# Newton's steps and the application of six layer norms, from VectorE to GpSimd

**Trace summary.** The page is one execution under the profiler, slowest core; times in us unless marked ns, Lnnn a source line. Parts: engine busy times, 40 slices in busy tenths (PEclk is TensorE's granted clock), DMA queues, the critical chain, the costliest instruction groups (busy, mean ns, idle before and its releaser), DMA issues.

```text
span 1061.8 us, 13854 instructions
## 1 busy us (share of the span) xinstructions
PE 924.0 (87%) x5276; PEld 559.2 (53%) x5276; DVE 667.7 (63%) x1204; ACT 463.9 (44%) x629; POOL 371.8 (35%) x264
## 2 busy tenths in 40 slices
PE   5998987778786899999999787689999999998876
PEld 2555643344444455554555586454555555556854
DVE  6777755565653765667655586537665676556953
ACT  5554453455432445454444343224455444443431
POOL 2242210000000464644545443006654644545420
PEclk9999886899887999999999988989999999998989
DMA  6000001003000200000000050000000000000000
GB/s 214 16 17 20 14 7 34 1 7 115 2 0 10 61 1 1 1 1 1 1 1 1 1 149 1 1 1 1 1 1 2 1 1 1 1 2 1 1 1 20
DMA packets 14301, 18.73 MB, mean 18 GB/s; under 512 B 1851, under 2 KB 11164, under 8 KB 14108
## 3 DMA queue, kind: packets, MB, share of 16 engines
q1 hardware_dynamic: 14236, 17.85, 5.6%
HBM read 14.58 MB, written 0.52 MB: 14 GB/s over the span
## 4 chain that ended last, share of the span: by engine, by line
PE 67%; DVE 22%; ACT 5%; issue 4%; POOL 1%; DVEq 0%; POOLq 0%
PE st L1016 11%; PE oacc L1032 11%; PE work L973 5%; PE work L990 4%; PE work L980 3%; PE oacc L1053 3%; PE oacc L1271 3%; PE work L1294 3%; DVE mneg L1667 2%; DVE mneg L1722 2%; PE oacc L1283 2%; DVE peak L1601 2%; PE work L1304 2%; PE oacc L1123 2%; PE work L1137 2%
## 5 line engine op out<-in xcount | busy, mean ns | idle before, releaser
L1722 DVE TENSOR_REDUCE mneg<-work 128x2 f32<-128x1024 f32 x128 | 156.0, 1222 | 99.5 <-PE work L990 99.3
L1398 ACT ACTIVATE probs<-st 128x1024 f32<-128x1024 f32 x128 | 131.1, 1024 | 97.1 <-PE st L1016 97.0
L897 POOL TENSOR_TENSOR psum<-psum,probs 128x1024 f32<-128x1024 f32 x64 | 151.1, 2360 | 63.6 <-ACT probs L1398 59.5
L897 POOL TENSOR_TENSOR psum<-probs 128x1024 f32<-128x1024 f32 x32 | 76.3, 2385 | 203.8 <-ACT probs L1398 203.8
L1032 PE MATMUL oacc<-probs,v 128*64 128x512 f32 x512 | 137.4, 615 | 0.0
L908 POOL TENSOR_TENSOR x_res<-x_res,rows 128x512 f32<-128x512 f32 x20 | 25.8, 1291 | 197.2 <-DVE z L1563 190.8
L1718 DVE TENSOR_TENSOR lo<-work,hi 128x1024 fp32r<-128x1024 f32 x32 | 39.2, 1225 | 73.0 <-ACT hi L1467 72.9
L1667 DVE TENSOR_REDUCE mneg<-work 128x8 f32<-128x616 f32 (+4 forms) x55 | 50.9, 943 | 32.5 <-PE work L1207 21.5
L990 PE MATMUL work<-hi 64*128 64x512 f32 x256 | 65.0, 503 | 7.2 <-DVE lo L1718 5.2
L973 PE MATMUL work<-hT,wa 128*128 128x512 f32 x128 | 65.2, 632 | 0.6 <-DVE rden L1592 0.2
L1016 PE MATMUL st<-hi 64*128 64x512 f32 x256 | 59.8, 459 | 4.0 <-ACT probs L1398 3.7
(11 more groups left out here) (226 smaller groups left out, 1922.9 us busy)
## 6 DMA issues: line engine op xcount, KB each, us to landing
kp<-k SPq DMA_DIRECT2D x32, 64.0 KB, 2.0
wa<-wts_in SPq DMA_DIRECT2D x2, 832.0 KB, 6.4
wb<-wts_in SPq DMA_DIRECT2D x1, 1344.0 KB, 11.6
rows<-rows_in SPq DMA_DIRECT2D x1, 896.0 KB, 6.6
w_l3m<-wts_in SPq DMA_DIRECT2D x1, 768.0 KB, 4.6
w_l2m<-wts_in SPq DMA_DIRECT2D x1, 768.0 KB, 4.2
ks<-k SPq DMA_DIRECT2D x32, 19.5 KB, 1.8
x_res<-x_in SPq DMA_DIRECT2D x2, 256.0 KB, 4.1
```

The source lines that it names most:

```text
L897: pool.tensor_tensor(total, one, probs2[:, u], ALU.add).then_inc(pair_added, 1)
L1398: act.activation(probs2[:, u], st[:, :, :], ACT.Exp, scale=HB ** -0.5).then_inc(st2_taken, 1)
L1722: dve.tensor_reduce(mneg[:, u, 0:HB + 1:HB], w[:, :, :], AX.X, ALU.max, negate=True).then_inc(work_free[it.slot], 1)
```

**Timings so far.**

- time, median of 3 runs: 1058.4 us
- the profiled execution: its time: 1063.48 us
- its span: 1061.8 us
- mean granted TensorE clock: 0.937
- PE busy: 924.0 us (87%)
- VectorE (DVE) busy: 667.7 us (63%)
- ScalarE (ACT) busy: 463.9 us (44%)
- GpSimd (POOL) busy: 371.8 us (35%)
- chain that ended last: PE 67%, DVE 22%, ACT 5%, issue 4%, POOL 1%

**Task.**

```python
def _layernorm(x, g, b):
    mu = jnp.mean(x, axis=-1, keepdims=True)
    var = jnp.var(x, axis=-1, keepdims=True)
    return (x - mu) * jax.lax.rsqrt(var + EPS) * g + b

x = _attn(_layernorm(x, ln1_g, ln1_b), _layernorm(x, ln1_g, ln1_b), ...) + x    # norm 1
x = _attn(_layernorm(x, ln2_g, ln2_b), context, ...) + x                        # norm 2
h = _layernorm(x, ln3_g, ln3_b) @ ff_w1 + ff_b1                                 # norm 3
u, gate = jnp.split(h, 2, axis=-1)
x = u * jax.nn.gelu(gate, approximate=False) @ ff_w2 + ff_b2 + x
```

**Patch.** For layers 2 and 3, norm 3 of both sequences and norm 2 of b = 1 (six norms) are split between two engines. VectorE does the statistics and, right behind them in job LS, the guess (`norm_seed`, three small operations). GpSimd does the three Newton steps (four dependent operations each, where VectorE had three), the four tile applications, and then the bias row as before. New semaphores carry the guess to GpSimd and z to TensorE; the other norms stay on VectorE.

```diff
@@ -513,6 +513,19 @@
     def st_count(self, what, layer, i, u=0):
         return self.st_use[what, layer, i, u] + 1
 
+    def on_pool(self, layer, norm, b):
+        return layer > 1 and (norm == 3 or norm == 2 and b == 1)
+
+    def pool_count(self, layer, norm, b):
+        at_ = self.nth["LZ", layer, norm, b]
+        return sum(what == "LZ" and self.nth[what, la, i, u] <= at_ and self.on_pool(la, i, u) for what, la, i, u in self.jobs)
+
+    def applied(self, layer, norm, b):
+        if self.on_pool(layer, norm, b):
+            return self.pool_count(layer, norm, b)
+        at_ = self.nth["LZ", layer, norm, b]
+        return sum(what == "LZ" and self.nth[what, la, i, u] <= at_ and not self.on_pool(la, i, u) for what, la, i, u in self.jobs)
+
     def weighed(self, g):
 
         sec, s = divmod(g, QSTEPS)
@@ -713,6 +726,7 @@
         hi_done = sem("hi_done")
         deep_ready = sem("deep_ready")
         ln_done = sem("ln_done")
+        seeded, pool_vec, pool_ln_done = sem("seeded"), sem("pool_vec"), sem("pool_ln_done")
         row_added = sem("row_added")
         h_split = sem("h_split")
         st2_full = sem("st2_full")
@@ -896,10 +910,36 @@
                     one = total
                 pool.tensor_tensor(total, one, probs2[:, u], ALU.add).then_inc(pair_added, 1)
 
+            pool_steps = [0]
+
+            def link(ins):
+
+                pool_steps[0] += 1
+                ins.then_inc(pool_vec, 1)
+                pool.wait_ge(pool_vec, pool_steps[0])
+
+            def norm_root(layer, norm, b):
+                pool.wait_ge(seeded, deep.pool_count(layer, norm, b))
+                v, y, half_y, cube = var_e[:, b, :], newton[:, b, 0, :], newton[:, b, 1, :], newton[:, b, 2, :]
+                for _ in range(3):
+                    link(pool.tensor_tensor(half_y, y, y, ALU.mult))
+                    link(pool.tensor_tensor(cube, half_y, v, ALU.mult))
+                    link(pool.tensor_scalar(cube, cube, -0.5, 1.5, ALU.mult, ALU.add))
+                    link(pool.tensor_tensor(y, cube, y, ALU.mult))
+
+            def norm_apply(layer, b):
+                for t in range(b * QT, (b + 1) * QT):
+                    ins = pool.tensor_scalar(z[:, t, :], x_res[:, t, :], mv[:, t, 0:1], newton[:, b, 0, t % QT:t % QT + 1],
+                                             ALU.subtract, ALU.mult)
+                ins.then_inc(pool_ln_done, 1)
+
             def add_bias(layer, norm, b):
                 name = "l%d%s" % (layer, ("sao", "cao", "b2")[norm - 1])
                 mine = x_res[:, b * QT:(b + 1) * QT, :]
-                pool.wait_ge(ln_done, deep.count("LZ", layer, norm, b))
+                if deep.on_pool(layer, norm, b):
+                    pool.wait_ge(pool_ln_done, deep.applied(layer, norm, b))
+                else:
+                    pool.wait_ge(ln_done, deep.applied(layer, norm, b))
                 if layer == 0 and norm == 1:
                     pool.wait_ge(consts_loaded, 32)
                 if layer == 1:
@@ -923,7 +963,11 @@
             for what, layer, i, u in deep.jobs:
                 if what == "SC":
                     add_units(layer, i, u)
+                elif what == "LR" and deep.on_pool(layer, i, u):
+                    norm_root(layer, i, u)
                 elif what == "LZ":
+                    if deep.on_pool(layer, i, u):
+                        norm_apply(layer, u)
                     add_bias(layer, i, u)
                 elif what == "ON":
                     scale_pair(layer, i)
@@ -955,7 +999,7 @@
                     src, last = x_res, deep.item("OUT", 0, b)
                     pe.wait_ge(work_free[last.slot], last.free())
                 else:
-                    pe.wait_ge(ln_done, deep.count("LZ", layer, norm, b))
+                    pe.wait_ge(pool_ln_done if deep.on_pool(layer, norm, b) else ln_done, deep.applied(layer, norm, b))
                 w = open_item(it)
                 for t in range(QT):
                     mm = pe.transpose(w[:, 0, t * P:(t + 1) * P], src[:, b * QT + t, :], ident[:])
@@ -1546,12 +1590,15 @@
                     ins = dve.bn_aggr(mv[:, t, :], stats[:, t, :])
                 link(ins)
 
+            def norm_seed(b):
+                v = var_e[:, b, :]
+                link(dve.tensor_scalar(v, mv[:, b * QT:(b + 1) * QT, 1], EPS, None, ALU.add))
+                link(dve.tensor_scalar(seed[:, b, :], v.bitcast(I32), 1, None, ALU.logical_shift_right))
+                return dve.tensor_scalar(newton[:, b, 0, :].bitcast(I32), seed[:, b, :], -1.0, 1597463007.0, ALU.mult, ALU.add)
+
             def norm_root(b):
-                mine = slice(b * QT, (b + 1) * QT)
                 v, y, half_y, cube = var_e[:, b, :], newton[:, b, 0, :], newton[:, b, 1, :], newton[:, b, 2, :]
-                link(dve.tensor_scalar(v, mv[:, mine, 1], EPS, None, ALU.add))
-                link(dve.tensor_scalar(seed[:, b, :], v.bitcast(I32), 1, None, ALU.logical_shift_right))
-                link(dve.tensor_scalar(y.bitcast(I32), seed[:, b, :], -1.0, 1597463007.0, ALU.mult, ALU.add))
+                link(norm_seed(b))
                 for _ in range(3):
                     link(dve.scalar_tensor_tensor(half_y, y, -0.5, v, ALU.mult, ALU.mult))
                     link(dve.tensor_tensor(cube, half_y, y, ALU.mult))
@@ -1704,9 +1751,11 @@
                     it = deep.items.get(job)
                     if what == "LS":
                         norm_stats(layer, i, u)
-                    elif what == "LR":
+                        if deep.on_pool(layer, i, u):
+                            norm_seed(u).then_inc(seeded, 1)
+                    elif what == "LR" and not deep.on_pool(layer, i, u):
                         norm_root(u)
-                    elif what == "LZ":
+                    elif what == "LZ" and not deep.on_pool(layer, i, u):
                         norm_apply(layer, u)
                     elif what == "LNT" and i == 2 and layer > 1:
                         dst = slice(u * T, (u + 1) * T)
```

**Forecast.** No engine was taken to bound alone: VectorE's unit work and TensorE's waits for it alternate. 2 layers x (1.75 - 0.3 + 0.6) = 4.1 us more, rounded down to 1062 us, range 1057 to 1067.5.

**After the run.** Run time went up by 1.1%.

The changed kernel takes 1070.51 us (median of 4 runs, 1067.83 to 1072.19) beside 1058.02 us before on the same chip: 12.5 us more, a ratio of 1.011 with a 95% interval of 1.0083 to 1.0137 (8.8 to 14.5 us). The ratio is not simply the quotient of the medians, so a loss told by it can differ from that of the medians by some tenths of a microsecond, and where it differs by more both are given. The forecast was 1062 us, 1057 to 1067.5.

What follows compares the result with a forecast made beforehand.

Steps and rivals of the forecast that it cites:

- The direction, and that VectorE's saved time would be hidden: Whole kernel: slower by over 0.3%, chance 0.52; at norm 3, b = 0, VectorE's 2.9 us are hidden behind z.
- The application, "about 0.4 us" a tile: On GpSimd, each norm: a quarter of the 1.22 us operation plus a fixed part, four applications 1.6 us.
- The Newton steps: On GpSimd, each norm: twelve dependent operations at an estimated 0.33 us a step, so 4.0 us.
- Norm 2 of b = 1, "costs 1.75 us": The reciprocal multiplication follows norm and bias row, ends near 991.7; transposes that began at 989.97 need it: 1.75 us.
- Norm 3 of b = 0, "gives 0.3 us": z comes near 1018.4, the MLP's first matmul near 1020.3 instead of 1020.66: 0.3 us gained.
- Norm 3 of b = 1, z "still comes within": z comes within the 5.4 us of the matmuls of 1038.75, so only the guess costs, 0.6 us.
- The price of 0.6 us for the guess: Norm 3, b = 1: the guess lies ahead of the gated product that releases the matmuls of 1038.75, costing 0.6 us.
- The sum, 2 x (1.75 - 0.3 + 0.6): Two layers, norm 2 of b = 1 and both norms 3 added: 4.1 us more, rounded down to 1062 us.
- The rival, that GpSimd's accesses or the load on the chip slow everything in proportion to the work moved: Whole kernel, set up in the experiments: a third of the loss, 4 us, per two of six norms; no chance given.

**Why the prediction was wrong.**

The kernel became 12.5 us slower, ratio 1.011 [1.0083, 1.0137], where about 4 us were forecast, and the time lies above the forecast's range. The main cause is that a norm on GpSimd takes 6.5 us from the first Newton step to z, where VectorE took 2.9 us, in two places of each of the last two layers that have no room for it: norm 2 of b = 1, where GpSimd's products for the next units queue behind it, and norm 3 of b = 1, where TensorE waits for z. With only these two on GpSimd the kernel takes 1070.22 us, ratio 1.0111, the whole loss. With GpSimd applying only two of the four tiles, so that the application takes 1.57 us a norm, the full change takes 1062.91 us, ratio 1.0051. Two steps of the forecast failed: the price of the application, and the claim that at norm 3 of b = 1 z would still come while TensorE was busy.

**The direction, and that VectorE's saved time would be hidden: right.** 2.9 us a norm left VectorE, and its busy time fell from 667.7 to 652.1 us; the time rose.

**The application, "about 0.4 us" a tile: wrong, the mis-sized term.** It was priced at a quarter of a 1.22 us operation of two tensors. That would have been near for its kind: from 200 ns for 4 columns and 1289 ns for 512, an operation of two tensors with 128 columns comes to an estimated 0.46 us. But the application is an operation with one tensor and two scalars per partition, and it took 792 ns a tile, 3.12 us a norm instead of 1.6. The Newton steps were over-priced the other way (0.28 us instead of 0.33, 3.4 instead of 4.0 us), so the norm took 6.5 us instead of 5.6. The run with half the application shows that most of the loss hangs on this term: the ratio falls from 1.011 to 1.0051. That this is about the forecast's size is partly luck. A norm then takes 5.0 us, less than the 5.6 us reckoned, norm 3 of b = 0 gives 1.0 us a layer, and the two others cost 2.3 and 1.4 us where 1.75 and 0.6 were reckoned. The Trainium skill, GPSIMD Engine Reference, section 4.1 Engine selection, calls elementwise work of one input on GpSimd "roughly line-rate" and puts that of two inputs at about twice VectorE's time. This trace disagrees for this operation of one tensor: 3.12 us for four tiles beside 1.12 us on VectorE, 2.8 times.

**Norm 2 of b = 1, "costs 1.75 us", because GpSimd's product for the next unit queues behind the norm: right in mechanism, too small.** The stage from the residual add ahead of the norm to the ninth unit's maximum grew by 3.1 us a layer. The product behind the norm and the bias row ended 9.05 us after the first Newton step instead of the 8.1 us reckoned, and the transposes and matmuls after the wait ran at a lower granted clock than before (in layer 3, ten matmuls in 2.22 us at 0.55, beside 1.93 us at 0.64). That the queue and not the late z does it is shown by GpSimd doing the work in vain while VectorE supplied z: that stage grew by the same 3.1 us, and the kernel by 5.8 us (ratio 1.0055; 4.9 us by the medians).

**Norm 3 of b = 0, "gives 0.3 us": about nothing, as forecast, though the sign was wrong.** The stage from the ninth maximum to the MLP's first matmul grew by 0.6 us in layer 2 and 0.1 us in layer 3; with this norm alone on GpSimd the stages grew by 0.15 us each, at a ratio of 1.0013 [0.9995, 1.0031]. With half the application it gained 1.0 us a layer, so here VectorE's time is worth something once the norm is short enough.

**Norm 3 of b = 1, z "still comes within" the 5.4 us that TensorE spends in the second matmuls of the MLP of b = 0: wrong, the step that failed.** The price of 0.6 us for the guess, which now stands ahead of the product that releases these matmuls, was about right (statistics to second matmuls 2.7 us instead of 2.2). But z came 0.4 us after the end of the matmuls even where they took 5.44 us, since the norm took 6.5 us instead of 5.6. And the 5.4 us were layer 3's row alone. In layer 2 of the same profile the same 32 matmuls took 3.8 us, at a granted clock of 1.00 instead of 0.68, and with the two norms of b = 1 on GpSimd, where they took 3.8 us in layer 3, TensorE waited 2.1 us for z. With z from GpSimd, five of the six stages from the first MLP matmul of b = 0 to that of b = 1 in three kernels' traces took 25.8 to 26.1 us and one 24.7; with z from VectorE, eight in four kernels' traces took 21.7 to 24.8 us (mean 23.3). That is 2.5 us a layer by the means, and 4.2 us by the run with this norm alone (ratio 1.004).

**The sum, 2 x (1.75 - 0.3 + 0.6): terms were added that are not independent.** Norm 2 alone cost 2.5 us and norm 3 of b = 1 alone 4.2 us, but both together 11.7 us. In the run with norm 2 alone the stages of norm 2 grew by 6.4 us, and the stages behind them ran at a higher granted clock (0.93 and 0.87 where the profile before has 0.87 and 0.81) and gave 3.0 us back; 1.6 us more came back between the layers. With norm 3 of b = 1 also on GpSimd a higher clock there ends in the wait for z, and in layer 3 of that kernel the sixteen matmuls behind the wait took 9.9 us at 0.72 where the full change took 7.3 us at 1.00. The stages of the two norms grew by 8.7 us in that trace, these matmuls by 2.6 us. Why the clock was granted that way, and how much of it falls so by chance from run to run (25 runs of the kernel before spread over 6 us on one chip), stays open: each kernel has only one trace.

**The rival, that GpSimd's accesses or the load on the chip slow everything in proportion to the work moved,** falls as the main cause: the same work in vain cost half of the loss, and a third of the work, norm 3 of b = 0, lengthened its own stages by 0.15 us each. Its median of 1061.57 us is 3.2 us above that before, so by the times alone a small cost of this kind is not excluded.

**What to carry to other kernels.**

Before work moves to an engine that is idle on average, ask at each place what stands in that engine's queue behind it and who waits for the result; here VectorE's saved time was hidden, and GpSimd's busy share of 35% hid products that TensorE was waiting for. Price an operation from a row of its own kind on that engine: an application of 128 columns with two scalars per partition took 792 ns, not a quarter of the 1216 ns of a two-tensor operation of 616. And a wait that "fits under" a stretch of matmuls must fit under it at the higher of the two clocks, here under 3.8 us and not only under 5.4, so look at every occurrence of the stretch.

**What the runs showed of the hardware.**

On GpSimd an operation of one tensor and two scalars took 193 ns for 4 columns (the scalars constants) and 792 ns for 128 (the scalars per partition). If constants and per-partition scalars cost the same, that is an estimated 4.8 ns a column; no run tells them apart. An operation of two tensors took 200 ns for 4 columns, 1289 ns for 512 and 2358 ns for 1024, 2.1 ns a column, and the product with the reciprocal, whose second operand is 8 values repeated, 1216 ns for 616, 1.7 ns a column. So the four applications, 512 columns in 3.12 us, cost 2.4 times one two-tensor operation of 512 columns.

The same 32 matmuls of the MLP took 3.81 or 5.44 us in one and the same kernel. Windows of the kernel before over them, in layer 2 and layer 3 (busy time of each engine, then granted clock, DMA share, GB/s):

```profile
673.50:677.20 3.70, 3.70 (x34) 3.70 (x35) 2.80 (x15) 0.00 (x0) 0.44 (x1) 1.00 0.01 4
1038.80:1044.10 5.30, 5.30 (x33) 5.30 (x34) 2.84 (x15) 0.00 (x0) 1.27 (x1) 0.68 0.00 0
```

The granted clock is 1.00 (2.4 GHz throughout) in the first and 0.68 (partly 1.2 GHz) in the second, after the same 1.99 us of idle time ahead of them.

A small VectorE operation was held while GpSimd had one running. Timeline of the kernel before, layer 2:

```profile
645.59 1.23 POOL L920 TENSOR_TENSOR e<-e,rsum 128x616 f32<-128x616 f32 x1 [3.26 <-DVE rsum L1612]
645.79 1.06 DVE L1554 TENSOR_SCALAR newton<-seed 128x4 int32<-128x4 int32 x1
```

VectorE's guess took 1.06 us, to the end of GpSimd's product, where it takes 0.17 us otherwise. In layer 3 of the same profile it took 1.06 us too, beside such a product that began at 1011.02. The Trainium skill, SBUF — State Buffer, section SBUF: two separate sides, says that of a VectorE operation in a two-port mode and a GpSimd operation the one that starts first locks the shared pair of ports for its whole instruction, and that the other one blocks. This row agrees with the blocking; the mode is not in the trace. In layer 3 of the full change, off the path that counts, VectorE's subtraction into h_lo took 1.56 us beside a product of GpSimd that had begun first, where it took 0.69 us before. In the run with half the application the subtraction began at 988.55, as one product was ending and 0.15 us ahead of the next; it took 0.74 us, and that next product 1.66 us instead of 1.22.
